# Edges of a node tile rounded up to single columns of 128 slots, with VectorE adding each column's sums to the tile's

### What is the reference?

```python
def gt_layer(edge_index, embeds, ...):            # 50000 edges, 8 heads of 16; twice
    rows, cols = edge_index
    q, k, v = (embeds[rows] @ qT), (embeds[cols] @ kT), (embeds[cols] @ vT)
    expAtt = exp(clip(einsum('ehd,ehd->eh', q, k), -10, 10))
    attNorm = segment_sum(expAtt, rows)[rows]
    res = (expAtt / (attNorm + 1e-08))[..., None] * v
    out = segment_sum(res, rows) + embeds
    return layernorm(out)

x = x + gnn(layernorm(x))                         # project, gt_layer twice, project back
...
e = leaky_relu(a_src[src] + a_dst[dst])           # 32768 edges and 3125 self loops, 4 heads
ee = exp(e - segment_max(e, dst)[dst])
alpha = ee / (segment_sum(ee, dst)[dst] + 1e-16)
agg = segment_sum(h[src] * alpha, dst) + b_gat    # scores: layernorm, mean over heads
w = softmax(top_k(scores, 2))
out = sum(g_i * (gelu(x @ W1[i] + b1[i]) @ W2[i] + b2[i]) for i in range(4))
```

### Which lines change?

- A tile's edges are rounded up to a whole number of single columns (UNIT = 128 slots) instead of pairs of 256. By the worst case, T1 goes to 416 and T2 to 280. `tmap` has one tile number for each column, so `past` and `ends` count columns, and every user of it loads twice as many numbers for the same columns: `fetch_q` one for each of its four columns, `lower` four for two, `look_up` and `add_messages` sixteen for eight.
- The two columns of a half round may belong to two tiles, so `add_up` has no accumulation and no identity matmul any more: four matmuls leave four separate sums in two PSUM banks. ScalarE's `keep_sums` goes. VectorE gets `add_sums(g)`: a load of four tile numbers into registers, and four additions PSUM + `AGG` into `AGG`, each of which waits for the one before (two columns may have the same tile). In the loop they stand one round late, behind `build_S` and ahead of the weighting; those of a body's last round stand at its end.
- A loop body has 52 rounds (R1) and runs twice; it had 10 and ran eleven times. The ring of fetched rows has four buffers (RB1) for five, and the wait for a cleared `AGG` (`zero`) goes, as VectorE itself clears it.
- The last chunk of the message stage is half as wide (`width`), and there are 18 chunks.

The core of the diff:

```diff
-    R1, RB1 = 10, 5
+    R1, RB1 = 52, 4
-    PAIR = 256
+    UNIT = 128
-    most = lambda edges, unit: -(-2 * ((edges + NT * (PAIR - 1)) // PAIR) // unit) * unit
-    T1, T2 = most(E1, G * R1), most(E2, G * R2)
+    most = lambda edges, unit: -(-((edges + NT * (UNIT - 1)) // UNIT) // unit) * unit
+    T1, T2 = most(E1, G * R1), most(E2, G)
...
-    NC = T2 // CW
+    NC = -(-T2 // CW)
+    width = lambda c: min(CW, T2 - c * CW)
...
-            def keep_sums(act, tmap_, g, e, sums, first_bank, width):
-                _, at = nc.values_load_multi_w_load_instructions(
-                    tmap_[0:1, ds(g * GP, GP)], engines=[nc.scalar.engine], min_val=0, max_val=NT - 1,
...
-                for u in range(GP):
-                    act.wait_ge(e["agg"], g * GP + u + 1 + 2 * GP)
-                    nc.scalar.copy(flat(sums[:, ds(at[u], 1), :]), bank(first_bank + u)[0:NP, 0:width]).then_inc(e["sum"], 1)
...
-            def add_up(e, ready, g, at, stationary, values, sums, width, units=range(GP)):
...
-                    pe.wait_ge(e["sum"], g * GP + u + 1)
-                    nc.tensor.matmul(b, ident[0:NP, 0:NP], flat(sums[:, ds(at[u], 1), :]), start=False, stop=True).then_inc(e["agg"], 1)
+            def add_up(e, par, g, rb):
+                pe.wait_ge(e["vals"], g + 1)
+                pe.wait_ge(e["sum"], (g + 1) * G)
+                for j in range(G):
+                    last = nc.tensor.matmul(bank(4 + j // 2)[0:NP, j % 2 * DV:(j % 2 + 1) * DV], S[:, rb, j, :], vals[:, par, j, :], start=True, stop=True)
+                    if j % 2:
+                        last.then_inc(e["agg"], 1)
...
-                fetch_q(0, node_tiles(tmap[0], 0, GP), 1)
+                fetch_q(0, node_tiles(tmap[0], 0, G), 1)
...
-                        at = node_tiles(tmap[0], g * GP, 2 * GP)
+                        at = node_tiles(tmap[0], g * G + G, G)
...
-                return node_tiles(tmap[1], c * CW // 2, CW // 2)
+                return node_tiles(tmap[1], c * CW, width(c))
...
+                                            adm16[:, ds(at[j], 1), :, :].rearrange("p a i h -> p (a i h)"), start=True, stop=True)
...
+                def add_sums(g):
+                    _, at = nc.values_load_multi_w_load_instructions(
+                        tmap[0][0:1, ds(g * G, G)], engines=[v.engine], min_val=0, max_val=NT - 1,
...
+                    for j in range(G):
+                        sums = flat(AGG[:, ds(at[j], 1), :])
+                        dve.wait_ge(e["agg"], g * GP + j // 2 + 1 + 2 * GP)
+                        dve.wait_ge(e["sum"], g * G + j + G)
+                        v.tensor_tensor(sums, bank(4 + j // 2)[0:NP, j % 2 * DV:(j % 2 + 1) * DV], sums, ALU.add).then_inc(e["sum"], 1)
...
                         build_S((r + 2) % RB1, g + 2)
                         some_tiles()
+                        if r > 0:
+                            add_sums(g - 1)
 
                         dve.wait_ge(e["exp"], g + 1)
...
+                    add_sums(it * R1 + R1 - 1)
...
-                    tmap[1][0:1, g * GP:(g + 1) * GP], engines=[v.engine], min_val=0, max_val=NT - 1,
+                    tmap[1][0:1, g * G:(g + 1) * G], engines=[v.engine], min_val=0, max_val=NT - 1,
```

More of the change, by code:

```diff
@@ L268, in graph_block_kernel @@
                                             ("norm", "xT", "xTc", "yvar", "ystd", "h", "hc")))]
-        ES = [{k: sem(f"s_e{k}{i}") for k in ("S", "tr", "ST", "q", "clip", "exp", "vals", "agg", "sum", "own", "zero")}
+        ES = [{k: sem(f"s_e{k}{i}") for k in ("S", "tr", "ST", "q", "clip", "exp", "vals", "agg", "sum", "own")}
               for i in range(2)]
@@ L572, in keep_transposed2 @@
             def keep_transposed2(c):
-                for q in range(2):
+                for q in range(width(c) // 8):
                     act.wait_ge(GS["tr2"], 2 * c + q + 1)
@@ L616, in count_tiles @@
                 pe.wait_ge(s["past"], 1)
-                nc.tensor.matmul(bank(7)[0:1, 0:T // 2], ones[0:NT - 1, 0:1], past[:, 0:T // 2], start=True, stop=True).then_inc(s["map"], 1)
+                nc.tensor.matmul(bank(7)[0:1, 0:T], ones[0:NT - 1, 0:1], past[:, 0:T], start=True, stop=True).then_inc(s["map"], 1)
             def open_slots(to):
@@ L737, in fetch_q @@
                     for j in range(G):
-                        last = nc.tensor.matmul(bank(2 + par)[:, j * 128:(j + 1) * 128], ST[:, par, j, :], flat(Q[:, ds(at[j // 2], 1), :]), start=True, stop=True)
+                        last = nc.tensor.matmul(bank(2 + par)[:, j * 128:(j + 1) * 128], ST[:, par, j, :], flat(Q[:, ds(at[j], 1), :]), start=True, stop=True)
                     last.then_inc(e["q"], 1)
                 pe.sem_inc(e["agg"], 2 * GP)
-                pe.wait_ge(e["zero"], 1)
                 if l == 0:
@@ L811, in transposed_S2 @@
                 pe.wait_ge(GS["S"], c + 1)
-                for j in range(CW):
+                for j in range(width(c)):
                     if c and j % 8 == 0:
@@ L819, in tiles_of @@
             def tiles_of(c):
[L820 removed]
+                return node_tiles(tmap[1], c * CW, width(c))
             def look_up(c, at):
[L824 removed]
+                pe.wait_ge(GS["ST"], 2 * c + width(c) // 8)
                 if c >= 2:
                     pe.wait_ge(GS["e"], c - 1)
[L827 removed]
+                for j in range(width(c)):
                     last = nc.tensor.matmul(bank(6 + c % 2)[:, j * NPART * 2 * HG:(j + 1) * NPART * 2 * HG], STg[:, c % 2, j, :],
[L829 removed]
+                                            adm16[:, ds(at[j], 1), :, :].rearrange("p a i h -> p (a i h)"), start=True, stop=True)
                 last.then_inc(GS["look"], 1)
@@ L834, in add_messages @@
                 pe.wait_ge(GS["msg"], c + 1)
-                for j in range(CW):
-                    last = nc.tensor.matmul(flat(gate_sums[:, ds(at[j // 2], 1), 0:NPART * DG]), Sg[c % 4][:, j // CB, :, j % CB],
+                for j in range(width(c)):
+                    last = nc.tensor.matmul(flat(gate_sums[:, ds(at[j], 1), 0:NPART * DG]), Sg[c % 4][:, j // CB, :, j % CB],
                                             msg16[:, c % 2, j, :, :].rearrange("p i d -> p (i d)"), start=False, stop=True, skip_group_check=True)
@@ L1114, in _ @@
                 meet(dve, 1 + 2 * l)
-                v.memset(AGG[:, :, :], 0.0).then_inc(e["zero"], 1)
+                dve.sem_inc(e["sum"], G)
+                own.did(v.memset(AGG[:, :, :], 0.0))
+                own.wait()
+                def add_sums(g):
+                    _, at = nc.values_load_multi_w_load_instructions(
+                        tmap[0][0:1, ds(g * G, G)], engines=[v.engine], min_val=0, max_val=NT - 1,
+                        skip_runtime_bounds_check_because="it counts up to 24 comparisons")
+                    for j in range(G):
[3 more added lines that the diff above has]
+                        v.tensor_tensor(sums, bank(4 + j // 2)[0:NP, j % 2 * DV:(j % 2 + 1) * DV], sums, ALU.add).then_inc(e["sum"], 1)
                 build_S(0, 0)
```

65 lines of the change are left out of this document (28 added, 37 removed).

### What did one profiled run look like?

One profiled execution on the slowest core, in us unless ns is written; L12 is line 12 of the kernel. 1 busy time (PEld: TensorE's weight loads), 2 busy tenths in 40 slices (PEclk: granted clock), 3 DMA queues, 4 the chain that ended last, 5 costly groups with the idle time before them and its releaser, 6 DMA issues. The chain is left out here.

```text
span 2385.0 us, 38729 instructions
## 1 busy us (share of the span) xinstructions
PE 1634.6 (69%) x10610; PEld 1368.9 (57%) x10611; DVE 1686.7 (71%) x3616; ACT 930.9 (39%) x2621; POOL 1198.1 (50%) x1190
## 2 busy tenths in 40 slices
PE   0699375777777776456777767763798888887660
PEld 0355154666666666246666666652597777776550
DVE  8999737666666665735555555546579999999768
ACT  0799243444444444232223222221254444442330
POOL 0000005777777777047777777770057777771000
PEclk9999687999999999679888888876589999999555
DMA  3000012333333336233333333364111111114404
GB/s 86 1 0 0 0 36 83 100 101 101 100 101 101 101 102 84 26 94 100 105 102 105 101 104 99 103 84 105 43 21 40 34 37 39 34 36 98 120 18 123
DMA packets 70362, 170.89 MB, mean 72 GB/s; under 512 B 22401, under 2 KB 31987, under 8 KB 70046
## 3 DMA queue, kind: packets, MB, share of 16 engines
q0 software_dynamic: 51968, 118.53, 20.5%
q1 hardware_dynamic: 17558, 48.46, 7.2%
q10 hardware_dynamic: 770, 3.20, 0.4%
HBM read 144.26 MB, written 25.85 MB: 71 GB/s over the span
## 5 line engine op out<-in xcount | busy, mean ns | idle before, releaser
L402 POOL DMA_INDIRECT region_k<-kv_tab,idx x880 | 879.7, 1000 | 726.7 <-SPq L283 459.3
L1139 DVE TENSOR_TENSOR region_a<-PS,region_k 128x512 f32<-128x512 f32 x220 | 152.2, 692 | 451.1 <-DMA region_k<-kv_tab,idx 423.3
L416 POOL DMA_INDIRECT region_c<-gate_tab,idx x304 | 317.6, 1045 | 232.9 <-DMA gate_tab<-hn 140.5
L712 PE MATMUL PS<-region_v,region_x 128*125 128x136 f32 x1760 | 335.3, 322 | 4.7 <-DVE region_v L1152 4.7
L702 PE MATMUL PS<-ident,region_x 128*125 128x128 bf16 x896 | 106.7, 246 | 314.5 <-DVE region_x L1111 313.4
L430 ACT COPY region_x<-PS 125x136 f32 x440 | 119.8, 272 | 472.4 <-PE PS L715 472.4
L712 PEld LDWEIGHTS PS<-region_v,region_x 128*125 128x125 f32 x1760 | 292.5, 228 | 6.2 <-DVE region_v L1152 6.1
L738 PE MATMUL PS<-region_c,region_v 125*128 x1776 | 289.1, 314 | 0.5 <-ACT region_v L525 0.5
L702 PEld LDWEIGHTS PS<-ident,region_x 128*125 128x125 bf16 x896 | 77.3, 148 | 360.9 <-DVE region_x L1111 349.5
L738 PEld LDWEIGHTS PS<-region_c,region_v 125*128 125x128 f32 x1776 | 252.8, 219 | 0.8 <-issue 0.8
L782 PE MATMUL PS<-region_a,region_v 128*125 128x256 f32 x800 | 198.0, 391 | 72.8 <-ACT region_v L553 38.3
(11 more groups left out here) (228 smaller groups left out, 2615.8 us busy)
## 6 DMA issues: line engine op xcount, KB each, us to landing
region_k<-kv_tab,idx POOLq DMA_INDIRECT x880
expert_tab<-region_k SPq DMA_DIRECT2D x25, 448.0 KB
region_a<-expert_tab SPq DMA_DIRECT2D x13, 448.0 KB
kv_tab<-region_b SPq DMA_DIRECT2D x10, 560.0 KB
region_c<-gate_tab,idx POOLq DMA_INDIRECT x304
region_x<-in_x SPq DMA_DIRECT2D x1, 2800.0 KB
x_tab<-region_x SPq DMA_DIRECT2D x5, 560.0 KB
region_x<-x_tab SPq DMA_DIRECT2D x1, 2800.0 KB
```

The lines of the kernel that those rows point to most:

```text
L402: nc.gpsimd.indirect_dma_start(out=kv[:, g % RB1, j, :], out_offset=None, in_=kv_tab, in_offset=bass.IndirectOffsetOnAxis(ap=idx[0][:, g * ...
L416: nc.gpsimd.indirect_dma_start(out=GAT[:, c, :], out_offset=None, in_=gate_tab, in_offset=bass.IndirectOffsetOnAxis(ap=idx[1][:, c:c + 1], ...
L712: nc.tensor.matmul(bank(4 + u)[0:stationary.shape[2], 0:width], stationary[:, j, :], part, start=(j == 2 * u and i == 0), stop=False)
L1139: o.did(v.tensor_tensor(prod[:, :, :], bank(2 + par).rearrange("p (j d) -> p j d", j=G), kv[:, rb, :, 0:D], ALU.mult))
```

### What were the times without the change?

| | us |
|---|---|
| median of 3 runs | 2387.29 |
| fastest, slowest | 2384.87, 2389.35 |
| the profiled execution | 2386.86 |
| its span in the profile | 2385.0 |

### What happened to the run time?

New time over old: 0.9745, so faster.

| | before | after |
|---|---|---|
| median, us | 2387.48 (4 runs, 2384.87 to 2389.35) | 2322.94 (4 runs, 2320.00 to 2335.36) |
| ratio | | 0.9745, 95% interval 0.9719 to 0.9771 |
| span of the profiled execution | 2385.0 | 2320.1 |

The account below looks back on a forecast made before the run. The gather was taken to set the edge layers' pace, VectorE the attention stage's, a TensorE-ScalarE chain the message stage's. -78 + 8 + 6 - 7 + 22 = -49 from 2386.9 gave 2338 us, range 2304 to 2384.

Parts of the forecast that it names:

- Fewer columns: Edge layers: each loses one ordinary round of 5.2 us and five slow ones of 6.78, -78 us for both.
- three are empty: Edge layers: of 104 rounds 101 hold edges and three are empty, for eight before; three slow ones at each end.
- VectorE's additions: Edge layers: four additions cost VectorE 1.6 us a round; first layer's round 5.3 for 5.22, +8 us; second hidden, 0.
- The loop of 52 rounds: Edge layers: the long body is fetched again after the jump, 2 us a layer (0 to 5); with loop ends +6 us.
- Attention stage: Six groups fewer, 33 us of VectorE, but TensorE's last units end the stage at 2180 for 2187.4: -7 us.
- Message stage: Chunk of 5.85 us grows by load and address operations, 31 us in 16 cycles, less 8.8 for fewer chunks: +22 us.
- +0.7 twice: Message stage: sixteen address operations for eight, 1.76 us for 1.07, in look-up and again in sums of each chunk.
- all of the pair is the address: Message stage, high end: the whole 0.13 us step of a matmul pair is address, 1.0 us more for look-up or sums.
- +1.95: Message stage: the rise of each chunk, from +0.52 for the load and +0.7 twice for addresses; 31 us over 16 cycles.
- Tile loads at 0.25 a value: Rival, message stage: a load of sixteen takes 4.0 us, 62 us in 16 cycles, 2400 us; chance 0.08.
- VectorE becomes the pace: Rival, first edge layer: additions at 0.55 us make the round 5.7, +40 over the forecast, 2378 us; chance 0.20.
- The load alone: Rival, message stage: only the longer load is paid, address operations hidden, 1.4 x 16 less, 2316 us; chance 0.13.

Follow-up runs that it names:

- before_spread: The kernel before the change, with the indices of its 32 empty columns set to rows that differ from lane to lane: 2365.85 us, ratio 0.9913.
- one_sum: The changed kernel without three of VectorE's four additions of a round (sums of columns 0 to 2 left out): 2327.82 us, ratio 0.9743.
- one_turn: The changed kernel with a loop body of 104 rounds that runs once, so no jump back within a layer: 2332.34 us, ratio 0.9764.
- clear_waited: The kernel before the change, with one wait of VectorE between the clearing of AGG and a layer's first S: 2384.15 us, ratio 0.9974.
- short_second: The changed kernel, its second edge layer with a loop body of 8 rounds that runs 13 times: 2329.93 us, ratio 0.9754.
- loads_early: The changed kernel with both loads of sixteen tile numbers of a message-stage cycle moved ahead of the look-up: 2308.51 us, ratio 0.9657.

### Why the prediction came out as it did

The sign held, and most of the mechanism; 2322.9 us lies in the range of 2304 to 2384, 15 us under the forecast. That it lies so near is in part luck, as misses of opposite sign cancelled. Step by step:

- **Fewer columns, -78.** Right in kind, and before_spread shows why the empty rounds were dear: all lanes share one row. The size missed: "three are empty" was counted as three slow rounds in each layer, and the first layer has none, as its last three take 5.2 us. VectorE was behind the gathers by then: from the loop's turn on, its product began some 8 us after GpSimd had issued the last gather of the round, for 3 ahead of the turn. So the slow transfers ended beside it: 4.7 us more gain. In one_sum, where it had caught up, and in one_turn, which has no turn, three slow rounds are there (6.0 to 7.4 us).
- **VectorE's additions, +8.** The terms were near (0.300 us, 0.454 apart for 0.43, the load at 0.34 hidden, the wait for TensorE over in time), and the tie is there (one_sum, one_turn). What failed is "so I put the round at 5.3", and the gather's 5.22 and 5.15 us taken as fixed. A gather's step is 1.25 us, 5.00 a round, and what lies above that is gathers that last longer than their usual 0.95 us. Summed over the first 400 gathers of a layer, that excess was 23.7 and 15.4 us before, and is 14.6 and 6.4 after, 9 us less in each. Of these, clear_waited explains 3.8, the first gather (it brings the first product 2.3 us nearer); what makes the rest smaller is shown for the second layer only. In the first it stays open: one_sum, with three additions of four gone, is back at 20.8 us, which would point to the additions between VectorE's other steps, but one_turn, with all four, has 25.5. In the second layer it isn't the additions, as one_sum has 4.6. There the excess goes with the number of the loop's turns: 5.8 us where the body runs once (one_turn), 6.4 where it runs twice, and 13.2 in short_second, where it runs thirteen times and the loop alone differs; before, where it ran eleven times, 11.6 without the first gather.
- **The loop of 52 rounds, +6.** A turn is twice as dear as forecast: 3.3 us for the jump (2 was said, 5 the high end), and 1.65 us of waiting with 1.7 of additions for "about 1 us more". But it isn't paid as a sum. In the second layer VectorE made it up, and the long body had a gain that the forecast lacks, fewer long gathers. In the first layer it was not made up, but kept VectorE behind the gathers, and so hid the slow rounds at the end. With it and the additions the first layer's rounds came out 1 us shorter in all than before, where 11 longer were forecast, and the second's 7 us shorter, where 3 longer were.
- **Attention stage, -7: -4.8.** As said, the last unit of TensorE ends the stage, and the six groups' 33 us don't show.
- **Message stage, +22: +33.** The load was right to 0.01 us (1.10 for 1.11). The address operations were mis-sized: +0.7 twice was taken, and 0.95 is what loads_early leaves, near the high end (1.0, "all of the pair is the address"). The 0.13 us that I had read as the step of a pair of matmuls is the step of one address with whatever hangs on it. 0.25 us more, twice, in 16 cycles are 8 of the 11 us; the other 3 stay open. (The terms of the forecast's +1.95 add up to 1.92, which changes nothing.)
- **The rivals.** Tile loads at 0.25 a value are out: 0.069 each. The Trainium skill's figure of about 200 ns a register ("Runtime: NRT & Kernel Launch", Instruction fetch mechanics) is for loads from HBM; the tile numbers come from SBUF, and for them the measured 0.069 decides. "VectorE becomes the pace" is half true, at a price of nothing: in the first layer VectorE waits for no gather, yet the round is no longer than the gather alone makes it. "The load alone" is out: the addresses cost 0.95 twice.

The misses had opposite signs: 19 and 11 us too little gain in the two layers, against 2 too much in the attention stage and 11 too little loss in the message stage, which leaves the 16 us between the two differences of the table.

### What carries over to other kernels?

Before a finer granule is built, count what is paid for each granule behind it: here one rounding served two lists, and 93 us of gain in the first hid that the second lost 28, in tile numbers and address operations that a chain of TensorE waits for. Padding has a price of its own where all of it points to one row; spreading its addresses gave 23 us without any other change. Where two engines stand level, a test that takes work from one and a test that adds to it tell it together; either alone would have misled.

### What did the runs show of the hardware that I had not expected?

A gather of 128 rows took 0.95 us of GpSimd, and up to 4.9 us where VectorE had S, an instruction with two SBUF inputs, queued directly behind the clearing of 2.89 us: the gather was held until S was done, and a wait between the two (clear_waited) took that away. The Trainium skill ("SBUF — State Buffer", Who interferes with whom) says that a VectorE instruction with two SBUF inputs contends with a GpSimd instruction that reads SBUF; the runs agree, and add that the holding can begin while that instruction still waits for its turn. That the two inputs are the reason is the skill's word; no run here varies their number. Columns whose 128 lanes fetch one row made a round of four gathers 6.7 us for 5.2, with the DMA engines at 0.83 of their time for 0.34 and fewer bytes moved.
